# A two-layer graph network on one core: keys, values and context sums done inside the second gather loop, and dispatch and combine with 128 partitions

**Profile.** How to read it: one execution, slowest core, us unless ns; L and a number is a source line. 1 busy time by engine, 2 the same in 40 slices (tenths; PEclk the granted TensorE clock), 3 DMA queues, 4 the chain that set the end, 5 groups by cost and what they waited for, 6 DMA issues and landing times. The chain is left out here.

```text
span 2605.5 us, 42056 instructions
## 1 busy us (share of the span) xinstructions
PE 1869.7 (72%) x10000; PEld 1496.9 (57%) x10000; DVE 1515.4 (58%) x3473; ACT 1004.0 (39%) x2313; POOL 1667.7 (64%) x1580
## 2 busy tenths in 40 slices
PE   1799678777777981998188666767666219999950
PEld 0689544433444881998077544444444219999950
DVE  8999565555554231665666566666666206666642
ACT  0688200000000331665333455555553116666630
POOL 0677677777776005887411577777773369888866
PEclk9999886778776975999599788898896559999985
DMA  8211133333334003664200233333333236666634
GB/s 315 64 48 49 55 105 103 104 105 105 104 104 86 0 0 111 241 227 170 49 21 20 74 107 107 108 108 108 108 108 45 88 110 229 234 250 228 241 123 120
DMA packets 140969, 305.09 MB, mean 117 GB/s; under 512 B 45888, under 2 KB 91526, under 8 KB 128267
## 3 DMA queue, kind: packets, MB, share of 16 engines
q0 software_dynamic: 64736, 130.55, 18.7%
q1 hardware_dynamic: 59680, 157.15, 16.9%
q10 hardware_dynamic: 16520, 17.01, 2.0%
HBM read 251.82 MB, written 46.23 MB: 114 GB/s over the span
## 5 line engine op out<-in xcount | busy, mean ns | idle before, releaser
L858 PE MATMUL p_part<-edge_rows,one_hot 128*125 128x256 f32 x1664 | 623.4, 493 | 297.7 <-DVE one_hot L664 123.9
L858 PEld LDWEIGHTS p_part<-edge_rows,one_hot 128*125 128x125 f32 x1664 | 327.0, 229 | 555.2 <-DVE one_hot L664 208.5
L599 POOL DMA_INDIRECT edge_rows<-xn_d,gather_idx x416 | 396.8, 954 | 137.8 <-issue 124.9
L599 POOL DMA_INDIRECT edge_rows<-xj_d,gather_idx x416 | 395.0, 950 | 136.5 <-issue 116.0
L1321 POOL TENSOR_TENSOR w_lo_e<-w_raw_early,w_hi_e 128x512 fp32r<-128x512 f32 x288 | 367.5, 1297 | 52.1 <-ACT w_hi_e L1275 50.2
L738 DVE TENSOR_TENSOR node_sums<-node_sums,p_part 125x256 f32 x416 | 175.1, 421 | 199.5 <-PE p_part L858 196.6
L348 POOL DMA_INDIRECT edges_d<-w_raw_early,edge_pos x175 | 169.8, 970 | 123.1 <-DVE edge_pos L438 65.4
L607 ACT ACTIVATE gather_idx<-sorted_edges 128x4 int32 (+1 forms) x214 | 42.5, 201 | 524.4 <-PE p_part L858 485.9
L1356 DVE CAST h_hi_e<-p_H_e 128x512 fp32r<-128x512 f32 x192 | 132.8, 692 | 188.6 <-ACT p_H_e L1292 188.6
L620 ACT ACTIVATE att<-a_rows,edge_rows 128x125 f32 x416 | 160.4, 397 | 211.9 <-DMA edge_rows<-xj_d,gather_idx 210.8
L1292 ACT ACTIVATE p_H_e<-p_H_e,bias_up_e 128x256 f32<-128x256 f32 x384 | 155.9, 446 | 203.2 <-PE p_H_e L1393 119.4
(11 more groups left out here) (317 smaller groups left out, 3996.6 us busy)
## 6 DMA issues: line engine op xcount, KB each, us to landing
w_raw_early<-in_f_w SPq DMA_DIRECT2D x74, 1024.0 KB, 7.1
w_raw_e<-in_f_w SPq DMA_DIRECT2D x24, 1024.0 KB, 5.4
rows_e<-rows_d SPq DMA_DIRECT2D x50, 256.0 KB, 4.4
rows_d<-zero_rows SPq DMA_DIRECT2D x24, 512.0 KB, 10.5
y_d<-out_rows_e ACTq DMA_DIRECT2D x48, 256.0 KB, 8.3
edge_rows<-xn_d,gather_idx POOLq DMA_INDIRECT x416, 2.7
edge_rows<-xj_d,gather_idx POOLq DMA_INDIRECT x416, 2.8
bias_down_e<-in_f_b SPq DMA_DIRECT2D x48, 128.0 KB, 6.3
```

Of the source, the lines that this page charges most:

```text
L599: g.indirect_dma_start(out=rows[:, s, :], out_offset=None, in_=table, in_offset=bass.IndirectOffsetOnAxis(ap=idx[:, s // QT, s % QT:s % QT ...
L858: nc.tensor.matmul(part[s % 4][0:P, 0:D], hot[:, s, :], rows[:, s, 0:D], start=True, stop=True).then_inc(summed, 1)
```

**Starting point.**

| | before |
|---|---|
| time, median of 3 runs | 2608.36 us (2607.74 to 2610.05) |
| the profiled execution | 2607.62 us, span 2605.5 us |
| TensorE (PE) busy | 1869.7 us, 72% of the span |
| GpSimd (POOL) busy | 1667.7 us, 64% |
| VectorE (DVE) busy | 1515.4 us, 58% |
| ScalarE (ACT) busy | 1004.0 us, 39% |
| mean granted clock of TensorE | 0.837 |

**Reference program.**

```python
xn = _layernorm(x)                                     # 3125 x 256
# graph step
x0_i = leaky(xn @ W1 + b1); x0_j = leaky(xn @ W2 + b2)
a1 = x0_i @ wa1 + ba1[0];   a2 = x0_j @ wa2 + ba2[0]
att = jax.nn.sigmoid(a1[row] + a2[col])                # 50,000 edges
gnn = jax.ops.segment_sum(att[:, None] * x0_j[col], row, num_segments=n) + xn
# linear attention, 8 heads of 32
q = elu(xn @ Wq.T) + 1.0; k, v = elu(xn @ Wk.T) + 1.0, xn @ Wv.T
D_inv = 1.0 / jnp.maximum(einsum('bhnd,bhd->bhn', q, k.sum(axis=2)), 1e-06)
context = einsum('bhnd,bhne->bhde', k, v)
mix = einsum('bhnd,bhde->bhne', q, context) * D_inv[..., None] @ Wproj.T + bproj
x = x + gnn + mix
# top 2 of 8 experts on layernorm(x), weighted and added to x
```

**Patch.** The keys, values and context sums leave `project`; its PSUM tiles get two buffers each. A new function, `attend`, takes the place of `aggregate` in the second layer (`aggregate` keeps the first). In the first 13 of its 26 gather rounds it makes keys, values and context sums, two node tiles a round; in the last 13 the queries, products and output projection, two node tiles a round (tile 26 is blank). Dispatch and combine transfers cover 128 partitions: the three rows that are no nodes are blanked once, sent to spare rows of the buffer, and fetched from row 0.

```diff
             project(nc, a, k)
-            aggregate(nc, a, k, 1)
+            attend(nc, a, k)
             route(nc, a, k, 1)
...
-            self.xn_all = sb("x_normed", [P, T + 1, D])
-            self.xn = self.xn_all[:, 0:T, :]
+            self.xn_all = sb("x_normed", [128, T + 1, D])
+            self.xn = self.xn_all[0:P, 0:T, :]
...
-        self.slots = sb("slots", [P, 2, T], I32)
-        self.back = sb("slots_back", [P, 2, T], I32)
+        self.slots = sb("slots", [128, 2, T], I32)
+        self.back = sb("slots_back", [128, 2, T], I32)
...
-        self.buf = [nc.dram_tensor("rows0_d", [X * ROW0 + CH + N, D], F32).ap(),
-                    nc.dram_tensor("rows1_d", [NCH * CH + CH, D], F32).ap()]
+        self.buf = [nc.dram_tensor("rows0_d", [X * ROW0 + CH + 128 * T, D], F32).ap(),
+                    nc.dram_tensor("rows1_d", [NCH * CH + CH + 2 * 128 * T, D], F32).ap()]
...
+                g.memset(k.xn_all[96:128, 0:T, :], 0.0).then_inc(blanked, 1)
                 g.sem_inc(consts, 1)
...
+def attend(nc, a, k):
+    H, QT = EB // 2, EB // 4
+    ROUNDS = ET // EB
+    AHEAD = 2
+    KV = T // 2
+    TB = ROUNDS - KV - 1
+    Q2 = 2 * P
+    assert TB == KV + 1
...
+        turned = sb("kv_rowsT", [128, KD, Q2])
+        low, kk, vv = sb("k_low", [P, 2, D]), sb("k_feat", [P, 2, D]), sb("v_rows", [P, 2, D + 1])
+        q_low, q, inv, mix = (sb(n, [128, KD, Q2]) for n in ("q_low", "q_T", "mix_inv", "mix_T"))
...
+        part = [c.enter_context(nc.psum_tensor(f"p_part1_{i}", [128, 512], F32)) for i in range(4)]
+        bank = [c.enter_context(nc.psum_tensor(f"p_mix{i}", [128, 512], F32)) for i in range(4)]
+        pK, pV, pc = bank[0], bank[1], bank[2:4]
+        pQ, pM, pY = bank[0], bank[1:3], bank[3]
...
+            def _(g):
+                g.memset(vv[:, :, D:D + 1], 1.0).then_inc(blank, 1)
+                g.memset(zero[:, :], 0.0).then_inc(blank, 1)
+                with g.Fori(0, ROUNDS) as r:
+                    for s in range(EB):
...
+                        g.indirect_dma_start(
...
+            @block.scalar
...
+                def key_step(r, s, n):
                     if s == 0:
+                        sc.wait_ge(kv_mm, 1 + r)
+                        sc.activation(turned[:, :, 0:n * P], k.xnT[:, :, bass.ds(r * Q2, n * P)], ACT.Copy)\
+                            .then_inc(turned_in, 1)
+                    if s == 5:
+                        sc.wait_ge(kv_mm, 1 + r + 1)
+                        sc.wait_ge(ctx_mm, 1 + r)
+                        sc.activation(vv[:, 0:n, 0:D], pV[0:P, 0:n * D].rearrange("p (u c) -> p u c", u=n), ACT.Copy)\
+                            .then_inc(v_ready, 1)
+                        sc.wait_ge(low_ready, r + 1)
+                        sc.activation(kk[:, 0:n, :], low[:, 0:n, :], ACT.Exp).then_inc(exp_ready, 1)
...
+                def tiles_of_round(r, step):
...
+                        step(s)
...
+                with sc.Fori(0, KV) as r:
+                    tiles_of_round(r, lambda s: key_step(r, s, 2))
+                tiles_of_round(KV, lambda s: key_step(KV, s, 1))
+                with sc.Fori(0, TB) as m:
+                    tiles_of_round(m + KV + 1, lambda s: mix_step(m, s))
+            @block.vector
+            def _(v):
...
+                def key_step(r, s, n):
+                    if s == 3:
+                        v.wait_ge(kv_mm, 1 + r + 1)
+                        v.wait_ge(k_ready, 1 + r)
+                        v.tensor_scalar(low[:, 0:n, :], pK[0:P, 0:n * D].rearrange("p (u c) -> p u c", u=n),
+                                        0.0, None, ALU.min).then_inc(low_ready, 1)
+                    if s == 7:
+                        v.wait_ge(exp_ready, r + 1)
+                        v.scalar_tensor_tensor(kk[:, 0:n, :], pK[0:P, 0:n * D].rearrange("p (u c) -> p u c", u=n),
+                                               0.0, kk[:, 0:n, :], ALU.max, ALU.add).then_inc(k_ready, 1)
+                    if s == 14 and n == 1:
+                        v.wait_ge(ctx_mm, 1 + KV + 1)
+                        for h in range(HEADS):
+                            i, at = h * HD // 128, h * HD % 128
+                            v.tensor_copy(k.ctx[at:at + HD, i, 0, at:at + HD], pc[i][at:at + HD, h * HD:(h + 1) * HD])\
+                                .then_inc(ctx_ready, 1)
+                            v.tensor_copy(k.ctx[at:at + HD, i, 1, at:at + HD],
+                                          pc[i][at:at + HD, D:D + 1].broadcast_to([HD, HD])).then_inc(ctx_ready, 1)
...
+            @block.tensor
...
+                def key_step(r, s, n):
+                    if s == 2:
+                        pe.wait_ge(turned_in, r + 1)
+                        pe.wait_ge(k_ready, 1 + r)
+                        pe.wait_ge(v_ready, 1 + r)
+                        for out, at in ((pK, 0), (pV, D)):
+                            for u in range(n):
+                                for i in range(KD):
+                                    last = nc.tensor.matmul(out[0:P, u * D:(u + 1) * D], turned[:, i, u * P:(u + 1) * P],
+                                                            w["m1_WkvT"][:, i, at:at + D], start=i == 0, stop=i == KD - 1)
+                        last.then_inc(kv_mm, 1)
+                    if s == 11:
+                        pe.wait_ge(k_ready, 1 + r + 1)
+                        pe.wait_ge(v_ready, 1 + r + 1)
+                        for u in range(n):
+                            for i in range(KD):
+                                last = nc.tensor.matmul(pc[i][:, 0:D + 1], kk[:, u, i * 128:(i + 1) * 128], vv[:, u, :],
+                                                        start=False, stop=n == 1)
+                        last.then_inc(ctx_mm, 1)
+                def mix_step(m, s):
+                    if s == 0:
+                        pe.wait_ge(ctx_ready, 2 * HEADS)
+                        pe.wait_ge(q_ready, 1 + m)
...
+                pe.wait_ge(blank, 2)
+                for i in range(KD):
+                    nc.tensor.matmul(pc[i][:, 0:D + 1], k.ones[0:1, :], zero[:, :], start=True, stop=False)
+                with pe.Fori(0, KV) as r:
+                    tiles_of_round(r, lambda s: key_step(r, s, 2))
+                tiles_of_round(KV, lambda s: key_step(KV, s, 1))
+                with pe.Fori(0, TB) as m:
+                    tiles_of_round(m + KV + 1, lambda s: mix_step(m, s))
...
-                g.iota(node_i[:, :], pattern=[[P, T]], base=X * ROW0 + CH, channel_multiplier=1).then_inc(iotas, 1)
+                g.iota(node_i[:, :], pattern=[[128, T]], base=X * ROW0 + CH, channel_multiplier=1).then_inc(iotas, 1)
+                g.iota(k.slots[:, 0:picks, :], pattern=[[128 * T, picks], [128, T]], base=(X * ROW0 + CH, NCH * CH + CH)[layer],
+                       channel_multiplier=1).then_inc(iotas, 1)
+                g.memset(k.back[:, 0:picks, :], 0).then_inc(iotas, 1)
...
                             out=k.buf[layer], out_offset=bass.IndirectOffsetOnAxis(ap=k.slots[:, i, t:t + 1], axis=0),
-                            in_=k.xn[:, t, :], in_offset=None).then_inc(scattered, 16)
+                            in_=k.xn_all[:, t, :], in_offset=None).then_inc(scattered, 16)
...
-        held = [c.enter_context(nc.sbuf_tensor(f"picked{i}_c{layer}", [P, T, D], F32)) for i in range(layer + 1)]
+        lanes = [c.enter_context(nc.sbuf_tensor(f"picked{i}_c{layer}", [128, T, D], F32)) for i in range(layer + 1)]
+        held = [rows[0:P, :, :] for rows in lanes]
...
                         g.indirect_dma_start(
-                            out=held[i][:, t, :], out_offset=None, in_=k.ybuf[layer],
+                            out=lanes[i][:, t, :], out_offset=None, in_=k.ybuf[layer],
                             in_offset=bass.IndirectOffsetOnAxis(ap=k.back[:, i, t:t + 1], axis=0)).then_inc(got[t], 16)
...
-        low, kk, vv = sb("k_low", [P, D]), sb("k_feat", [P, GT, D]), sb("v_rows", [P, GT, D + 1])
         xi = sb("xi_T", [128, GT, KD, P])
-        ba, warm = sb("ba12", [128, 1]), sb("warm", [128, 1])
-        zero = sb("zero_row", [1, D + 1])
-        pT, pJ, pK, pV, pI, pA = (ps(n) for n in ("p_pT", "p_xj", "p_k", "p_v", "p_xi", "p_a1"))
-        pc = [ps(f"p_ctx{i}") for i in range(KD)]
+        ba = sb("ba12", [128, 1])
+        pT, pJ, pI, pA = ([ps(f"{n}{i}") for i in range(2)] for n in ("p_pT", "p_xj", "p_xi", "p_a1"))
         normed, turned, copied, kept = sem("p_normed"), sem("p_turned"), sem("p_copied"), sem("p_kept")
...
-                g.memset(vv[:, :, D], 1.0).then_inc(init, 1)
-                g.memset(zero[:, :], 0.0).then_inc(init, 1)
                 g.memset(k.ctx[:, :, :, :], 0.0).then_inc(init, 1)
                 g.memset(k.x_all[:, T, :], 0.0).then_inc(init, 1)
                 g.memset(k.xnT[:, :, N:N + P], 0.0).then_inc(init, 1)
+                g.wait_ge(init, 4)
+                g.memset(k.xn_all[96:128, 0:T, :], 0.0).then_inc(init, 1)
...
```

(141 more changed lines are left out.)

252 lines of the change are left out of this document (151 added, 101 removed).

**Forecast.** The prediction took the projection as a chain of small steps and the gather loop as paced by GpSimd's indirect transfers. Its terms, -48 + 3 + 8 - 37 = -74 us, gave 2534 us, range 2506 to 2564 us.

**After the run.** Faster: a run takes 1.1% less time than it did.

The changed kernel takes 2579.1 us (median of 4 runs, 2577.6 to 2580.85) against 2608.05 us: ratio 0.9888, 95% interval 0.9871 to 0.9905, 29 us or 1.1% faster. The profiled execution took 2578.02 us, its span is 2576.1 us.

| from the moment before to this one | before, at | after, at | stretch, change |
|---|---|---|---|
| first dispatch transfer, layer 1 | 994.1 us | 991.7 us | -2.4 us |
| first combine transfer, layer 1 (dispatch, experts) | 1234.7 | 1225.5 | -6.8 |
| first normalized rows of the projection (combine, blank) | 1296.6 | 1287.2 | -0.2 |
| first gather transfer (projection) | 1458.1 | 1411.4 | -37.3 |
| first instruction of routing (gather loop) | 1992.9 | 1991.2 | +45.0 |

What follows compares the result with a forecast made beforehand.

Steps and rivals of the forecast that it cites:

- The moved work should hide, at 8 us: Second layer's gather loop, paced by GpSimd: other engines have room for the moved work; staging behind its two-tile bursts may cost 8 us.
- Projection 48 us less, the blank 3 us more: Second layer's projection: about 110 us expected, 48 us less; a new GpSimd blank holds the first tile back some 3 us.
- Dispatch and combine 37 us less, nearly all on the path: Both layers: 75 dispatch and 75 combine transfers save 0.22 and 0.28 us each, 37 us; experts and kernel end wait for them.
- The 128 partitions are the reason: Dispatch and combine: transfers with 125 partitions take 1190 and 1247 ns, forms with 128 take 950 and 970 ns, because of 128.

**Why the prediction was wrong.**

The forecast was 2534 us (2506 to 2564); measured were 2579.1 us, faster as forecast, but by 29 us instead of 74.

**The main cause.** Each part that was meant to save time did, but the gather loop, which was to hide the moved work, became 45 us longer. With the 128-partition dispatch and combine alone, projection and loop left as they were, the kernel took 2571.25 us. So the transfers are worth 35 us, more than the whole gain, and the move of keys, values and context sums costs 8 us net: 37 us less in the projection, 45 us more in the loop.

**"The moved work should hide, at 8 us" (wrong; this step failed).** The step read the idle time of TensorE, VectorE and ScalarE (busy 229, 215 and 178 of 325 us) as room. It was no room for work that depends on itself. Before, a round took 20.1 us, GpSimd's pace of 16 transfers of 1.25 us, whether TensorE's granted clock was 0.83 or 0.91: the attention of one node tile, a chain of some ten steps from engine to engine, fitted beside it. With two node tiles at once the steps of the chain are longer (the reciprocal 3.27 us instead of 1.71), and the last step, the query matmuls behind the output projection, starts the next round's chain. The chain is now longer than GpSimd's 16 transfers, and it sets the round: 22.7 us in the last 13 rounds. ScalarE stages the next indices only behind sums that stand in the same queues, so inside the loop GpSimd waited for them 50.5 us instead of 10.4 (the 20.5 us that the prediction read held 10.1 us ahead of the first transfer).

TensorE's matmuls are part of this chain, so its clock now counts. The same round took 21.7 us at a granted clock of 0.92, 22.9 us at 0.85 and 23.7 us at 0.78: each time TensorE's busy time and 5.1 to 5.6 us more, in which it waited, 3.0 us of them for the reciprocal. The prediction had no term for this. The clock is not the whole of it, for at 0.92 the round is still 1.6 us over GpSimd's pace.

Three runs bear on these rounds. With the reciprocal replaced by a multiplication, 2.86 us shorter, the rounds fell to 20.3 us (20.1 to 20.4 us at a clock of 0.83 too) and the kernel to 2550.1 us: a step of VectorE was in the line. With the reciprocal split in two, its product a tile later, they took 23.8 us at a clock of 0.79, as the changed kernel's do at 0.78: a shorter step alone gives nothing, because TensorE then waited for the product, which needs both halves. With the same work but the query matmuls moved ahead of the output projection, the rounds fell to 20.6 us and the kernel to 2552.47 us. Of these 2.0 us a round some 0.5 us show at equal clock (0.92); the rest came with a clock of 0.94 instead of 0.86, and the new order brought that clock in a way that no run took apart. So it is the length of the chain that sets the round, not the length of one step, and neither the idle share of an engine nor the sum of its work told it ahead.

In the first 13 rounds the chain is another one: ScalarE stood 4.35 us in a round for the key and value matmuls and then needed 3.8 us for copy, exponential and two table loads, and made no edge factors in that time. With its steps and VectorE's four tiles later in the round, the context sums two, and no other change there, these rounds fell from 21.6 to 19.95 us, and not by the clock alone: at 0.85 a round took 20.2 us, where the changed kernel's take 21.9 to 22.4 us at 0.84 and 0.85. (The run had the split reciprocal in its other half and took 2578.2 us in all.)

A guess that fell: making the one-hot matrices five tiles ahead instead of two in the last 13 rounds, so that TensorE has stock during the long steps, made the kernel 53 us slower (2632.21 us); with four ahead in the first 13 as well it took 2663.56 us. A one-hot far ahead needs a factor far ahead, and VectorE, which works in order, waited for it up to 4.54 us with the current tile's work behind it.

**"Projection 48 us less, the blank 3 us more" (right in kind, 11 us off).** From the first normalized rows to the first gather transfer the stretch fell from 161.5 to 124.2 us, and the blank (5.43 us on GpSimd) put the first normalized rows 7.5 us behind the stage's first instruction instead of 4.1: the 3 us forecast. It did so by holding VectorE: a step of the normalization that took 0.18 us before now took 3.75 us and ended with the blank. The forecast gave five rounds 110 us in all (50 us less than the stretch of 160 us that it started from, not 48); they take 23.3 us each, 116.5 us, and another 7.7 us pass to the first gather, which the sum had left out. The stall at a round's start was as forecast, 5.6 us, at four of the five starts; left out of the sum were VectorE's waits for ScalarE, 10.0 us.

**"Dispatch and combine 37 us less, nearly all on the path" (right).** A transfer fell from 1190 to 961 ns and from 1247 to 1037 ns; alone, with the blank's 3.4 us against it, the form gave 35 us.

**"The 128 partitions are the reason" (right).** Number, order and rows of the transfers were otherwise the same.

**What to carry to other kernels.**

Idle time on an engine is room only for work that nothing waits for. When a step is doubled to halve its count, add up the chain that goes through it once a round, each step behind what its in-order engine has queued ahead, and compare that with the pace of the loop: here 20.0 us were free and 22.7 us were needed. Add it up at the clock that TensorE is granted, for its matmuls are in the chain: the same round took 21.7 or 23.7 us. Where the chain is too long, look first for a step that can be queued earlier on its engine (2.0 us a round here without any change of work, some 0.5 us of it at equal clock), and be careful with making things further ahead: an in-order engine then waits for inputs further ahead. When two runs differ in TensorE's clock, compare rounds at equal clock before a gain is put down to the edit's own reason.

**What the runs showed of the hardware.**

**An indirect transfer with 125 partitions costs GpSimd more than one with 128.** In dispatch the median was 1188 ns with 125 and 960 ns with 128, in combine 1211 and 946 ns, although more rows move; from issue to landing 3.8 us became 2.4 us, and 4.2 us became 3.0 us. The 150 transfers put 64736 - 52736 = 12000 fewer packets on GpSimd's queue, 80 less each. The Trainium skill, in "DMA: Bandwidth & Descriptors" under "Why a DMA increments its semaphore by 16 and not by 1", says that a transfer is spread over the largest number of DMA engines, up to 16, that divides the size of the slowest dimension on both of its sides. The shorter landing at 128 goes that way; on how many engines a transfer ran no row here shows.

**VectorE is held while GpSimd adds.** In the projection of the changed kernel (timeline):

```profile
1344.00 0.42 DVE L1823 SCALAR_TENSOR_TENSOR xi_T<-xi_T 128x250 f32<-128x250 f32 x1 [0.90 <-ACT xi_T L1786]
...
1348.32 2.89 POOL L1746 TENSOR_TENSOR x_res<-x_res,x_normed 125x1280 f32<-125x1280 f32 x1 [17.84 <-ACT x_normed L1774]
...
1348.84 2.65 DVE L1823 SCALAR_TENSOR_TENSOR xi_T<-xi_T 128x250 f32<-128x250 f32 x1 [0.73 <-ACT xi_T L1786]
...
1351.30 2.94 POOL L1748 TENSOR_TENSOR x_res<-x_res,w_m_bp 125x1280 f32<-125x1280 f32 x1
1351.41 3.10 DVE L1826 SCALAR_TENSOR_TENSOR xj<-xj_z 125x256 f32<-125x256 f32 x1
```

The same VectorE step takes 0.42 us alone and 2.65 us when it begins 0.5 us behind a GpSimd add; it ends 0.3 us behind the add, and so does the next one, 3.10 us. That is 4.9 us in this round, shown as busy time, not as a wait. The Trainium skill, in "SBUF — State Buffer" under "SBUF: two separate sides", says that a VectorE step with two SBUF inputs and a GpSimd step that reads SBUF take one pair of ports in turn, each for a whole instruction; the trace agrees (2.65 and 3.10 us against 0.42). Steps like these were held before the change too (means of 814 and 764 ns over 25 tiles), so the hold does not explain the forecast's miss in the projection. Leaving the adds out was not tried.

**The last rounds go with TensorE's granted clock.** Three successive rounds of the changed kernel and two of the run with the query matmuls early, from one start of the query tile to the next (busy time by engine; the figure after the engines is the clock, a mean of the two levels, 1.2 and 2.4 GHz):

```profile
1811.35:1833.02 21.67, 16.06 (x57) 10.75 (x56) 15.47 (x36) 9.41 (x25) 14.94 (x16) 0.92 0.35 100
1833.02:1855.89 22.87, 17.38 (x57) 11.64 (x56) 16.13 (x38) 9.41 (x25) 15.57 (x17) 0.85 0.33 95
1855.89:1879.61 23.72, 18.64 (x57) 12.86 (x56) 15.87 (x37) 9.41 (x24) 15.32 (x17) 0.78 0.33 91
```

```profile
1839.86:1860.81 20.95, 15.74 (x56) 10.76 (x56) 15.74 (x37) 9.29 (x25) 15.32 (x17) 0.92 0.39 108
1860.81:1880.43 19.62, 14.40 (x56) 9.64 (x56) 15.76 (x37) 9.29 (x25) 14.94 (x16) 1.00 0.38 105
```

A round is longer by what TensorE's same matmuls take longer. In the changed kernel the low clock shows behind the wait for the reciprocal: after 3.02 us without work for TensorE, the stretch that holds the output projection and the queries had a clock of 0.59 in one round (1803.71 to 1811.35 us) and 0.73 in the next (1826.75 to 1833.02 us), and the projection's eight matmuls took 3.62 and 3.31 us. With the query matmuls early the wait is 2.36 us, and in a round at 1.00 the same eight took 1.99 us. Over twelve rounds the mean was 0.86 in the changed kernel and 0.94 with the queries early:

```profile
1697.00:1940.00 243.00, 181.20 (x660) 122.51 (x661) 186.31 (x437) 110.29 (x282) 183.25 (x194) 0.94 0.40 106
```
